# The causal mask of a 64-token attention, added in PSUM by TensorE instead of by VectorE

**Profiler page.** One profiled execution on the slowest core, in us unless ns is written; L12 is line 12 of the kernel. 1 busy time (PEld: TensorE's weight loads), 2 busy tenths in 40 slices (PEclk: granted clock), 3 DMA queues, 4 the chain that ended last, 5 costly groups with the idle time before them and its releaser, 6 DMA issues.

```text
span 294.4 us, 6499 instructions
## 1 busy us (share of the span) xinstructions
PE 270.8 (92%) x2672; PEld 207.6 (71%) x2672; DVE 185.3 (63%) x333; ACT 112.0 (38%) x203; POOL 110.3 (37%) x108
## 2 busy tenths in 40 slices
PE   7787877999999989969698999999999999999995
PEld 2524435788388666758577877787888888778895
DVE  3136885953289398462772766755766657998872
ACT  1301522452133543644162656533335424433420
POOL 3111422221003452664420573763624636353341
PEclk9999999999999999999997999999999999999999
DMA  6959374761000070048100193323000200000002
GB/s 207 406 226 363 138 277 152 231 108 39 2 2 0 2 144 3 0 95 170 25 2 0 29 185 77 71 74 72 2 0 14 63 0 2 2 0 2 2 0 71
DMA packets 35516, 23.99 MB, mean 81 GB/s; under 512 B 29848, under 2 KB 33568, under 8 KB 33952
## 3 DMA queue, kind: packets, MB, share of 16 engines
q1 hardware_dynamic: 35296, 23.06, 27.4%
q0 software_dynamic: 192, 0.52, 0.6%
HBM read 23.06 MB, written 0.52 MB: 80 GB/s over the span
## 4 chain that ended last, share of the span: by engine, by line
PE 69%; DVE 13%; DMA 7%; POOL 5%; ACT 2%; issue 2%; SPq 1%; DVEq 0%; ACTq 0%
PE banks L684 14%; PE banks L561 10%; PE banks L781 8%; PE banks L766 6%; PE banks L740 6%; PE banks L727 5%; PE banks L568 4%; DMA big<-in_ctxT 3%; PE banks L751 3%; PE banks L624 2%; DMA raw<-in_w_qk 2%; POOL w_lo L1266 2%; PE banks L400 1%; POOL E L1245 1%; PE banks L476 1%
## 5 line engine op out<-in xcount | busy, mean ns | idle before, releaser
L1266 POOL TENSOR_TENSOR w_lo<-raw,w_hi 128x512 fp32r<-128x512 f32 x32 | 41.8, 1327 | 39.0 <-ACT w_hi L931 39.0
L1254 POOL TENSOR_TENSOR E<-E,recip 128x512 f32<-128x512 f32 x16 | 16.7, 1043 | 39.5 <-DVE recip L1582 39.5
L931 ACT ACTIVATE PT<-banks 128x512 f32<-128x512 f32 x32 | 18.5, 597 | 33.3 <-PE banks L751 23.5
L561 PE MATMUL banks<-xnT,w 128*128 128x256 f32 x128 | 29.9, 384 | 0.0
L561 PEld LDWEIGHTS banks<-xnT,w 128*128 128x128 f32 x128 | 23.6, 190 | 3.4 <-issue 0.2
L1568 DVE TENSOR_REDUCE mx<-banks 128x8 f32<-128x512 f32 x16 | 11.0, 690 | 23.4 <-PE banks L740 23.4
L1068 ACT ACTIVATE w<-banks,qk_bias 128x512 f32<-128x512 f32 x16 | 11.0, 688 | 34.2 <-PE banks L684 34.2
L1563 DVE SCALAR_TENSOR_TENSOR w<-banks,qk_bias,w 128x1024 f32<-128x1024 f32 x16 | 20.2, 1263 | 5.6 <-issue 3.7
L1591 DVE SCALAR_TENSOR_TENSOR w<-banks,v_bias,w 128x1024 f32<-128x1024 f32 x16 | 20.4, 1277 | 4.6 <-PE banks L766 4.6
L684 PE MATMUL banks<-x_hi,w_hi 128*128 128x512 f32 x64 | 22.2, 429 | 0.0
L931 ACT ACTIVATE w_hi<-raw 128x512 fp32r<-128x512 f32 x32 | 18.1, 621 | 5.7 <-DMA raw<-in_w_qk 4.5
(11 more groups left out here) (147 smaller groups left out, 575.3 us busy)
## 6 DMA issues: line engine op xcount, KB each, us to landing
big<-in_ctxT SPq DMA_DIRECT2D x8, 1024.0 KB, 8.7
raw<-in_w_qk SPq DMA_DIRECT2D x16, 256.0 KB, 4.9
raw<-in_w_v SPq DMA_DIRECT2D x8, 256.0 KB, 4.1
raw<-in_w_o SPq DMA_DIRECT2D x32, 64.0 KB, 2.6
w<-in_w2q SPq DMA_DIRECT2D x1, 1024.0 KB, 4.7
w<-in_w2k SPq DMA_DIRECT2D x1, 1024.0 KB, 6.8
w<-in_w2v SPq DMA_DIRECT2D x1, 1024.0 KB, 4.8
w<-in_w2o SPq DMA_DIRECT2D x1, 1024.0 KB, 6.9
```

Of the source, the lines that this page charges most:

```text
L561: last = mm(into[:, D * i:D * i + D], w[:, c, j * P:(j + 1) * P], xnT[:, c, 2 * P * pair:2 * P * pair + 2 * P], start=(c == 0), stop=(c == ...
L931: return nc.scalar.activation(dst, src, ACT.Copy)
L1266: nc.gpsimd.tensor_tensor(low, whole, high, ALU.subtract).then_inc(w_lo_made, 1)
```

**Starting point.**

- time, median of 3 runs: 295.73 us (294.51 to 297.08)
- profiled execution: 296.22 us, span 294.4 us
- TensorE busy: 270.8 us, 92% of the span, granted clock 0.994
- VectorE busy: 185.3 us, 63%
- ScalarE busy: 112.0 us, 38%
- GpSimd busy: 110.3 us, 37%
- chain that ended last, by engine: TensorE 69%, VectorE 13%, DMA 7%, GpSimd 5%

**Task.**

```python
q, k, v = (proj(wq), proj(wk), proj(wv))
scores = jnp.einsum('bhqd,bhkd->bhqk', q, k) * scale
causal = jnp.tril(jnp.ones((S, S), dtype=bool))
scores = jnp.where(causal, scores, -jnp.inf)
probs = jax.nn.softmax(scores, axis=-1)
out = jnp.einsum('bhqk,bhkd->bhqd', probs, v)
out = out.transpose(0, 2, 1, 3).reshape(B, S, N_HEADS * HEAD_DIM)
return jnp.einsum('bse,he->bsh', out, wo)
```

**Patch.** Ahead of each tile's scores, TensorE multiplies the identity with the mask, repeated over the eight heads of a bank, in four products that start the accumulation; the scores are added on top of it. VectorE's mask step is gone. The maximum and the subtraction read the banks, the subtraction writes `E`, and the banks come free after the subtraction. Three later stages that reuse the banks wait for the subtraction too.

```diff
             def scores2(t):
...
-                wait(pe, s2_masked, 2 * t)
+                wait(pe, s2_sub, 2 * t)
+                for h2 in range(2):
+                    r = slice(64 * h2, 64 * h2 + 64)
+                    for b in range(2):
+                        mm(bank[h2][64 * b:64 * b + 64, :].rearrange("p (h k) -> p h k", h=HP), ident[r, r],
+                           causal[r].unsqueeze(1).to_broadcast([64, HP, L]), start=True, stop=False,
+                           tile_position=(64 * h2, 64 * b), skip_group_check=True)
                 for p in range(HP):
                     for b in range(2):
                         tokens = slice(t * P + 64 * b, t * P + 64 * b + 64)
                         for h2 in range(2):
                             r = slice(64 * h2, 64 * h2 + 64)
                             last = mm(bank[h2][64 * b:64 * b + 64, L * p:L * p + L], qk2T[r, 0, p, tokens],
-                                      qk2T[r, 1, p, tokens], start=True, stop=True, tile_position=(64 * h2, 64 * b))
+                                      qk2T[r, 1, p, tokens], start=False, stop=True, tile_position=(64 * h2, 64 * b),
+                                      skip_group_check=True)
...
-            def mask2(t):
-                wait(dve, pT2_made, 2 * (t - 1))
-                for half in range(2):
-                    dve.wait_ge(s2_made, 2 * t + half + 1)
-                    ve.tensor_tensor(by_parity(E[:, t % 2], half), bank[half][:, :].rearrange("p (h k) -> p h k", h=8),
-                                     causal.unsqueeze(1).to_broadcast([P, 8, L]), ALU.add).then_inc(s2_masked, 1)
-
             def max2(t):
                 for half in range(2):
                     hs = slice(8 * half, 8 * half + 8)
-                    dve.wait_ge(s2_masked, 2 * t + half + 1)
-                    ve.tensor_reduce(mx[:, t % 2, hs], by_parity(E[:, t % 2], half), AX.X, ALU.max).then_inc(s2_max, 1)
+                    dve.wait_ge(s2_made, 2 * t + half + 1)
+                    ve.tensor_reduce(mx[:, t % 2, hs], bank[half][:, :].rearrange("p (h k) -> p h k", h=8), AX.X, ALU.max)\
+                      .then_inc(s2_max, 1)

             def less_max2(t):
+                wait(dve, pT2_made, 2 * (t - 1))
                 for half in range(2):
                     hs = slice(8 * half, 8 * half + 8)
-                    part = by_parity(E[:, t % 2], half)
                     dve.wait_ge(s2_max, 2 * t + half + 1)
-                    ve.tensor_tensor(part, part, bc(mx[:, t % 2, hs], L), ALU.subtract).then_inc(s2_sub, 1)
+                    ve.tensor_tensor(by_parity(E[:, t % 2], half), bank[half][:, :].rearrange("p (h k) -> p h k", h=8),
+                                     bc(mx[:, t % 2, hs], L), ALU.subtract).then_inc(s2_sub, 1)
...
-            mask2(0)
             softmax2(0)
             copy_projected(13)
-            mask2(1)
             sum2(0)
             copy_projected(15)
             softmax2(1)
             copy_projected(17)
             sum2(1)
             copy_projected(19)
-            mask2(2)
             copy_o2(0, 0)
             softmax2(2)
             copy_projected(21)
             copy_o2(0, 1)
-            mask2(3)
             sum2(2)
             copy_o2(1, 0)
             max2(3)
```

More of the change, by code:

```diff
@@ L229, in build @@
         p2_act, p2_dve = sem("p2_act"), sem("p2_dve")
-        s2_made, s2_masked, s2_max, s2_sub, s2_exp, s2_sum, s2_recip, s2_p = (
-            sem(f"s2_{n}") for n in ("made", "masked", "max", "sub", "exp", "sum", "recip", "p"))
+        s2_made, s2_max, s2_sub, s2_exp, s2_sum, s2_recip, s2_p = (
+            sem(f"s2_{n}") for n in ("made", "max", "sub", "exp", "sum", "recip", "p"))
         pT2_made, pT2_copied = sem("pT2_made"), sem("pT2_copied")
@@ L635, in router_hidden @@
                 if pair == 0:
-                    pe.wait_ge(s2_masked, 2 * NT)
+                    pe.wait_ge(s2_sub, 2 * NT)
                 for t in (2 * pair, 2 * pair + 1):
```

**Effect.** Change in run time: +1.2%.

The changed kernel took 299.11 us (median of 11 runs, 294.86 to 300.25), the kernel before 295.30 us (median of 11 runs in the same comparison, 291.12 to 300.92). The ratio is 1.0125, 95% interval 1.0081 to 1.0169: slower by 1.25%, about 3.7 us. A ratio is taken over the runs of each kernel that lie within 1.5% of its fastest, so it can differ from the ratio of two medians.

What follows compares the result with a forecast made beforehand. The prediction took TensorE to set the order from 76 to 123 us. Products +4.8, bank wait +0.5 and closed gaps -0.9 gave +4.4 us, so 300.1 us, range 297.0 to 303.0.

Steps and rivals of the forecast that it cites:

- TensorE bounds the stretch, and a microsecond added there reaches the end: From 76 to 123 us TensorE runs nearly without a gap; each microsecond added to it arrives at the end.
- The products cost 1.2 us a tile, 4.8 us in all: On TensorE, eight 512-column mask records a tile, expected to overlap somewhat: 1.2 us a tile, 4.8 us in all.
- A new wait of 0.5 us for the banks: Score banks come free only after the subtraction, so TensorE waits about 0.5 us before the second scores; later tiles have room.
- Of 5 us of mask taken off VectorE only 0.9 us count: Of about 5 us mask removed from VectorE, only two TensorE gaps behind queued copies count, 0.42 and 0.48 us.
- The sum: Whole kernel: +4.8 + 0.5 - 0.9 = +4.4 us, so about 300.1 us, all carried to the end.
- The way to the other side: Mask products on all four corners at once: 0.45 us a tile, 1.8 us, giving 296.6 us; no separate chance given.

**Why the prediction was right in direction, and by which terms it missed the size.**

The main cause: the four mask products of each tile add 0.87 us of TensorE time, 3.5 us over the four tiles, in a stretch where TensorE has hardly a gap. The products put alone into the kernel before, with VectorE's mask kept, took 297.90 us at a granted clock of 0.987 (mean of three runs) where the kernel before took 294.35 us (mean of eleven) and the whole change 297.55 us (mean of three). The change without the products, leaving the mask out, took 296.04 us in the mean at a clock of 0.980 to 0.982, the kernel before 296.09 us at 0.980 and 0.981. Below, "the stretch" runs from the value projections to the sum of the attention output of the first two tiles: 48.87 us before, 51.99 us after, 48.52 us after without the products.

- **TensorE bounds the stretch, and a microsecond added there reaches the end.** This held. With the products issued twice the stretch grew from 51.99 to 55.48 us, and the kernel from 297.07 us (mean of three runs, 296.13 to 298.64) to 300.80 us (one run) at one granted clock (0.988). The reading behind it, that the chain of waits stays on TensorE up to the sum, was not exact: from 101.27 to 108.91 us the chain of the kernel before ran over VectorE, through the third tile's mask, maximum and subtraction and three copies. TensorE had work of its own beside most of it and lost only two gaps, of 0.42 and 0.48 us, in which it waited for a copy of head outputs.
- **The products cost 1.2 us a tile, 4.8 us in all.** This was too much: it was 0.87 us a tile, 3.5 us in all. The forecast took 0.22 us for each 512-column record as the price without overlap (1.77 us a tile) and the scores' 1.09 us as one with overlap, and put its guess between them because the masks go one row half after the other. The same products with row halves alternating took the same 1.03 us on the chain, so that reason for a higher price was wrong. The scores' pass over as many columns was the nearer row. The Trainium skill, page "TensorEngine Tiling (Array Packing)", section "Key Properties", says that different corners of the array can run products in parallel; the trace agrees, as the eight records took 0.87/8 = 0.11 us each where the 64-wide records of the value projections took 0.22 us.
- **A new wait of 0.5 us for the banks.** It came where it was expected, ahead of the second tile's scores, but at 0.76 us: the forecast left out the 0.14 us between the end of the subtraction and the start of the products, and took off the mask's full 1.29 us where the next step started 1.21 us after the mask. Together these are 0.22 of the 0.26 us. Later tiles had room, as forecast.
- **Of 5 us of mask taken off VectorE only 0.9 us count.** This held: the two gaps closed, and VectorE's busy time in the stretch fell by 6.7 us (31.9 to 25.2 us) without moving the end otherwise. The second gap had a second reason that the forecast did not see: the subtraction ahead of it, slowed beside GpSimd, took 2.94 us against 1.28 us. Another 0.2 us, not forecast, came from head products that no longer started from a standstill.
- **The sum.** Forecast +4.4 us and 300.1 us. The stretch grew by 3.12 us (by these terms 3.48 + 0.76 - 0.90 - 0.2 = 3.14), and the median by 3.8 us to 299.11 us. The step that failed is the size of the products' term, 1.3 us too large, partly made up by the wait that was 0.26 us too small. That the median came within 1.0 us of the forecast is in part luck, as it grew 0.7 us more than the stretch.
- **The way to the other side**, all four corners at once for 0.45 us a tile, did not come about: 0.87 us is nearly twice that, and half of the 1.77 us without overlap, as if two corners ran at a time. No run shows whether that is what happens.

The two profiled executions alone would have told the opposite, 294.4 us of span before and 293.0 us after. Of the 1.46 us between them, 3.12 us were lost in the changed stretch, and 0.7 us at the first load, 2.3 us at a load of key weights that came late in one execution, and 1.6 us around a stretch of half clock went the other way. In a second trace of the kernel before, that late load was not on the chain, and the changed stretch was 48.86 us again (48.87 in the first).

What stays open: the median differs by 3.8 us and the stretch by 3.12 us. At equal granted clock the means differ by 3.2 us (0.987), 3.8 us (0.981) and 3.6 us (0.998, one run of each, where a run of the kernel before at 1.000 was itself 1.2 us longer than the one at 0.998), and by 1.2 to 2.1 us at three clocks where the kernel before has one run each. In a second comparison the two medians lay only 0.8 us apart (297.14 and 296.33 us), with runs of the kernel before at clocks down to 0.965. The remainder lies within what single executions differ by, and no run separates it.

**What to carry to other kernels.**

Work moved to the engine that sets the order cost its full time here, whatever it took off an engine that waits: count the idle time in front of the bound engine that the relief would close (0.9 us), not the busy time that it removes (6.7 us). The products with the identity, over as many columns as the scores, cost about as much time of TensorE as the scores themselves (0.87 and 0.93 us a tile), and a buffer read by two steps instead of one is held longer, which has to be looked up as a wait of its own (0.76 us). When two single profiles differ by less than executions of one kernel do, compare the changed stretch in both, at the clock granted there, and the runs at one granted clock.

**What the runs showed of the hardware that was not expected.**

The time of a kernel went with the mean granted clock: the kernel before took 291.28 and 292.52 us at 0.998 and 1.000, 294.35 us in the mean at 0.987, 296.09 us at 0.980 and 0.981, and 298.07 and 299.88 us at 0.971. The profiled execution of the kernel before, with its late load of key weights, is an exception, 296.22 us at 0.994 where two runs at 0.993 took 293.70 and 293.80 us. In the eight traces no stretch at half clock fell between the value projections and the first sum of the attention output; in one of the kernel before it fell on the output product behind it, which took 5.64 us instead of 3.65 us, and in that of the products added to the kernel before it did the same (5.56 us).

A subtraction whose large operand lay in SBUF took longer beside GpSimd, the same subtraction with that operand in PSUM did not. The timelines of VectorE and of GpSimd in the kernel before, third tile:

```profile
104.51 2.94 DVE L1464 TENSOR_TENSOR E<-E,mx 128x512 f32<-128x512 f32 x2
...
101.44 5.46 POOL L1266 TENSOR_TENSOR w_lo<-raw,w_hi 128x512 fp32r<-128x512 f32 x4 [4.19 <-ACT w_hi L931]
```

and of VectorE in the changed kernel, with GpSimd's four subtractions from 103.31 us on, 5.00 us long:

```profile
105.15 1.28 DVE L1465 TENSOR_TENSOR E<-banks,mx 128x512 f32<-128x512 f32 x2
```

The two took 2.94 us (2.93 us in the second trace of the kernel before) against 1.28 us. With the products added to the kernel before, where GpSimd ran beside the two for only the first 1.05 us, they took 2.20 us. The maximum, which reads one large operand from SBUF, took 1.28 us beside GpSimd in the kernel before and was not slowed. Whether GpSimd is slowed in turn stays open: its four took 5.46 us in the kernel before, but 4.99 us with the products added, and 5.00 us in the changed kernel.

In the kernel before the slow subtraction stood on the chain ahead of TensorE's gap of 0.48 us. An estimate from these rows: the mask (1.29 us) and the time that the subtraction lost (2.94 - 1.28 = 1.66 us) are each more than the gap, so that taking away either would have closed it. No run takes away one alone.

The load of the second group's key weights took 6.92 us on the chain in one trace of the kernel before and 6.72 us in that of the changed kernel without the products, and was not on the chain in the other six traces. Why it is late in some executions was not tried.
